# Fourier stage: one more depthwise tap of the second channel block on TensorE, one fewer on ScalarE

### What does this kernel compute?

```python
x = jnp.einsum('bchw,oc->bohw', x, w_in)                 # 64 -> 384 channels
xf = jnp.fft.rfft2(patches_8x8(x)) * fft_filter          # per channel and frequency
x = back_to_image(jnp.fft.irfft2(xf, s=(8, 8)))
x = lax.conv_general_dilated(x, w_dw, (1, 1), [(1, 1), (1, 1)], feature_group_count=384)   # depthwise 3x3
x1, x2 = jnp.split(x, 2, axis=1)
x = jax.nn.gelu(x1, approximate=False) * x2
return jnp.einsum('bchw,oc->bohw', x, w_out)             # 192 -> 64 channels
```

### Which lines change?

The second block of 128 channels has its first two taps on TensorE and two on ScalarE, in place of one and three. The tables below it follow from `N_PE`: `T_PE[1]` gets a second tap, `T_ACT[1]` loses it, and GpSimd adds two terms for that block. VectorE's taps are the same.

```diff
-    N_PE = (1, 1, 2)
+    N_PE = (1, 2, 2)
     ND = 5
     T_PE = [TAPS[:n] for n in N_PE]
     T_ACT = [TAPS[n:9 - ND] for n in N_PE]
```

### What does the profiler show before the change?

How to read it: one execution, slowest core, us unless ns; L and a number is a source line. 1 busy time by engine, 2 the same in 40 slices (tenths; PEclk the granted TensorE clock), 3 DMA queues, 4 the chain that set the end, 5 groups by cost and what they waited for, 6 DMA issues and landing times. The chain is left out here.

```text
span 20989.2 us, 183109 instructions
## 1 busy us (share of the span) xinstructions
PE 14861.7 (71%) x47074; PEld 5371.7 (26%) x47074; DVE 19418.5 (93%) x12666; ACT 11489.1 (55%) x12716; POOL 15404.5 (73%) x6584
## 2 busy tenths in 40 slices
PE   4886667666666666666666666666666668888885
PEld 2331222222222222222222222222222224444444
DVE  5778999999999999999999999999999979999996
ACT  1115555555555555555555555555555546666663
POOL 3766777777777777777777777777777759999991
PEclk8887777777777777777777777777777779999997
DMA  3224444444444444444444444444444421111113
GB/s 118 95 87 113 112 116 112 112 116 113 113 116 111 113 116 112 114 116 110 114 116 111 115 116 109 115 115 111 115 116 108 115 76 30 30 30 30 32 30 132
DMA packets 574458, 2089.44 MB, mean 100 GB/s; under 512 B 70785, under 2 KB 88051, under 8 KB 550067
## 3 DMA queue, kind: packets, MB, share of 16 engines
q1 hardware_dynamic: 569122, 2081.45, 39.6%
q10 hardware_dynamic: 5265, 7.14, 0.1%
HBM read 856.39 MB, written 158.18 MB: 48 GB/s over the span
## 5 line engine op out<-in xcount | busy, mean ns | idle before, releaser
L1287 POOL TENSOR_TENSOR prod<-h,c_bc 128x1024 f32<-128x1024 f32 x4096 | 9579.2, 2353 | 4060.9 <-PE py L992 3096.7
L1246 DVE TENSOR_TENSOR_SCAN h<-da,state,px 128x1024 f32<-128x1024 f32 x4096 | 9613.5, 2347 | 193.1 <-DVE px L1239 24.3
L1133 ACT ACTIVATE da<-d_bc,a_neg 128x1024 f32<-128x1024 f32 x4096 | 4673.9, 1147 | 4649.5 <-DVE h L1246 4615.1
L1239 DVE TENSOR_TENSOR px<-px,du_bc 128x1024 f32<-128x1024 f32 x4096 | 5046.2, 1232 | 358.1 <-PE px L925 139.3
L925 PE MATMUL px<-cf,bsel 32*128 32x512 f32 x4096 | 3107.6, 897 | 3164.8 <-DVE h L1246 3164.7
L992 PE MATMUL py<-prod,ysel 128*32 128x512 f32 x16384 | 2737.6, 801 | 1592.0 <-POOL prod L1287 1591.9
L1874 POOL TENSOR_TENSOR acc<-acc,ta 128x1024 f32<-128x1024 f32 (+1 forms) x1040 | 2426.8, 2343 | 393.7 <-DVE acc L1774 269.6
L925 PEld LDWEIGHTS px<-cf,bsel 32*128 32x128 f32 x4096 | 954.3, 256 | 4960.9 <-DVE h L1246 4005.3
L1774 DVE SCALAR_TENSOR_TENSOR p_c<-zb,w_dw,p_c 128x1024 f32<-128x1024 f32 (+1 forms) x1560 | 1987.0, 1274 | 42.4 <-PE p_c L1546 9.9
L992 PEld LDWEIGHTS py<-prod,ysel 128*32 128x32 f32 x16384 | 511.5, 132 | 3840.0 <-POOL prod L1287 2821.9
L1673 ACT ACTIVATE ta<-zb,w_dw 128x1024 f32<-128x1024 f32 (+1 forms) x1040 | 1171.2, 1131 | 357.0 <-POOL acc L1874 334.7
(11 more groups left out here) (219 smaller groups left out, 18304.0 us busy)
## 6 DMA issues: line engine op xcount, KB each, us to landing
d_bc<-delta SPq DMA_DIRECT2D x1024, 512.0 KB, 8.1
du_bc<-du SPq DMA_DIRECT2D x1024, 512.0 KB, 7.7
c_bc<-c_rows_dram SPq DMA_DIRECT2D x1024, 512.0 KB, 4.0
hx<-x_dram SPq DMA_DIRECT2D x252, 256.5 KB, 4.8
st_x<-in_x_dram SPq DMA_DIRECT2D x32, 1024.0 KB, 4.9
ax<-in_x_dram SPq DMA_DIRECT2D x64, 512.0 KB, 3.4
xr<-x_dram SPq DMA_DIRECT2D x64, 512.0 KB, 5.9
x_dram<-xo SPq DMA_DIRECT2D x64, 512.0 KB, 5.2
```

The lines of the kernel that those rows point to most:

```text
L1133: nc.scalar.activation(da[n % 4][:, :], d_bc[:, n % J, :], ACT.Exp, scale=a_neg[t.l][:, n:n + 1]).then_inc(da_done, 1)
L1239: nc.vector.tensor_tensor(out=x[:, :], in0=px[q % 2][:, :], in1=du_bc[:, j, :], op=ALU.mult).then_inc(m1_done, 1)
L1246: nc.vector.tensor_tensor_scan(h[:, n % 8, :], da[n % 4][:, :], x[:, :], state[:, 2 * t.l + t.b, n:n + 1], ALU.mult, ALU.add).then_inc(sca ...
L1287: nc.gpsimd.tensor_tensor(out=prod[j][:, :], in0=h[:, n % 8, :], in1=c_bc[q % 2][:, :], op=ALU.mult).then_inc(m2_done, 1)
```

### How long did it take before?

| | before |
|---|---|
| median of three runs | 20991.97 us (20986.7 to 20992.22) |
| the profiled execution | 20990.97 us, span 20989.2 us |
| 18000 to 19000 us: VectorE busy | 921.57 us |
| the same: GpSimd busy | 918.66 us |
| the same: TensorE busy | 834.14 us, granted clock 0.98 |
| the same: ScalarE busy | 652.91 us |

### What happened to the run time?

Slower: a run takes 0.89% more time than it did.

The kernel became slower: 21177.63 us, the median of six runs (21161.34 to 21187.46), against 20990.53 us for the kernel before, now also the median of six. The ratio is 1.0089, with a 95% interval of 1.0076 to 1.0102: 187 us more.

A forecast was written before the change was run, and what follows sets the result against it. VectorE was taken to pace the Fourier stage, waiting for TensorE. Added waits of 2.7 us a slot, 173 us in 64 slots, were cut to about two thirds, 112 us, giving 21104 us, range 21000 to 21190.

The forecast's parts named there:

- VectorE paces the stage: Steady Fourier stage: VectorE's taps run back to back; nearly all it loses is 65.7 us in 1000, waiting for TensorE's p_fr.
- A second tap costs 1.72 us on TensorE: TensorE's convolutions: one tap took 1.88 us, two 3.60, so two convolutions a slot grow by 1.72 us each.
- Before the seventh filter product all of it adds: At a slot's seventh filter product VectorE already waits 1.09 us, so all 1.72 us of the longer convolution adds.
- a slack of 0.73 us becomes a wait of 1.0: At a slot's first filter product, the longer convolution uses up 0.73 us of slack and leaves VectorE waiting 1.0 us.
- the upper sum: Added waits before the first and seventh filter products together: 2.7 us a slot, 173 us in 64 slots.
- part returns: A later VectorE finds later products ready and ScalarE, less held, places blocks earlier; about two thirds, 112 us, was kept.
- The strongest rival: p_fr waits are really ScalarE's, held by GpSimd; relief removes half, 107 us faster, to 20885 us; faster was given 0.14.

### Why was the prediction right on the side and low on the size?

The main cause: two TensorE convolutions in each of the Fourier stage's 64 slots take two taps in place of one, 3.60 us in place of 1.88, and VectorE waits for the TensorE products queued behind them. VectorE's idle time before its filter product grew from 273.5 to 461.4 us: 187.9 us, where the median time grew by 187. With the second TensorE tap added and no ScalarE tap taken away, the kernel took 21183.72 us; with the ScalarE tap taken away and none added, 20976.74 us, against 20989.0 for the kernel before in both. So the loss is in TensorE's half alone.

A smaller part of it is TensorE's clock. The two images of a strip make a pair of slots, and ahead of the first slot of a pair TensorE is idle for 3.5 us. The convolution behind that idle time often ran at a lower clock, in both kernels; it cost VectorE 0.74 us a pair before and 1.34 after. That is about 19 of the 189 us by which the waits at the filter products grew.

The forecast was 21104 us, in a range of 21000 to 21190. 21177.63 us came: 12 us inside the upper end, and a loss of 187 us where 112 was forecast. Point by point:

- *VectorE paces the stage and loses time only at the filter product, waiting for TensorE's product.* Right, and it is where the whole loss appeared.
- *A second tap costs 1.72 us on TensorE.* Right: 1.88 us became 3.60.
- *Before the seventh filter product all of it adds, in every slot.* In the first slot of each pair the wait went from 1.09 to 2.81 us, just 1.72. In the second there had been no wait, and it became 1.42: a slack of 0.30 us that the prediction, read from one slot, had not seen.
- *Before the first filter product a slack of 0.73 us becomes a wait of 1.0.* The second slot of a pair shows 0.96, and the first 0.90 wherever the clock stayed up. But the first shows 2.24 on average (0.74 before), as in 19 pairs of 24 the clock had fallen and the convolution took 5.40 us. The prediction missed this term; it was read from a pair in which the kernel before did not pay it.
- *Of the upper sum of 173 us part returns, and two thirds stay.* This is the step that failed: as good as nothing returned. The waits at the fifth, sixth and eighth products are the same to 0.01 us. At the third, 0.33 us came back in the first slot of a pair and 0.64 was added in the second, so they grew from 1.77 to 2.08 us a pair. The relief of ScalarE and GpSimd, which was to give part of it, was 12 us when made alone, with 1 inside the interval of the ratio. That the upper sum comes so near the 189 us of the waits is partly luck, as the clock and the third product, left out of it, are offset by the slack that it did not see.
- *The strongest rival: VectorE's waits are really ScalarE's, held by GpSimd, so that relief there makes the kernel 107 us faster.* With the ScalarE tap taken away and none added, ScalarE's wait for GpSimd fell from 97.5 to 50.6 us in 1000, but VectorE's wait for TensorE only from 273.5 to 262.9 us over the whole span. The rival is out.

Why did nothing return? Between VectorE's release of unit 1's convolution (the one ahead of the first product) and the eighth product, TensorE works through one queue, and its next product starts only when VectorE has emptied the single `p_f` buffer. A later VectorE therefore finds nothing ready ahead of time, and what goes beyond the slack is passed on whole. This is read from the code and the waits; a second buffer was not tried. Two runs fit it. With the same extra tap given to units 0 and 3 in place of 1 and 4 the kernel took 21090.23 us, 87 less: unit 0's convolution runs where TensorE is partly idle, and the clock stayed up there, about 43 of the 87 us. With unit 1's convolution moved behind the first product only 47 us came back, since 44 us of new wait appeared at the residual add, which needs a product behind the same convolution. About 25 of these 47 us are the clock as well, which fell in 8 pairs of 25 there.

The Trainium skill, Perfetto Trace Analysis, Optimization Strategy, advises to find the gaps on the engine that one is working on and to ask which instruction ends them. The trace agrees: GpSimd was 92% busy and ScalarE was held by it for 97.5 us in 1000, but of VectorE's 78 us of idle time 65.7 were ended by TensorE's product, and there the tap was paid for.

### What carries over to other kernels?

When work is moved between engines, ask whose gap the pacing engine has. Work added to the engine that ends the gap counts in full beyond the slack that is there; whether a second buffer would change that was not tried here. The same work cost 101 us in place of 187 in another place of the queue: look for the stretch in which the receiving engine waits for the pacing one. Read every kind of slot (here two), and several of each, since slack, waits and the clock differ from one to the next.

### What did the runs show of the hardware that was not expected?

TensorE's granted clock fell behind an idle time of 3.5 us, and not every time: a convolution of two taps (eight matmul records) took 5.40 us (granted clock 0.59 in its first 3.60 us) in 19 pairs of slots out of 24, and 3.70 us in the other five, behind the same idle time. With the convolution ahead made twice, which cut the idle time to 1.83 us, it took 3.70 us in every pair, and the kernel gained 42 us by doing more work. With the first product moved into that idle time, which left 2.69 us of it, the convolution still took 5.40 us or more in 8 pairs of 25. The Trainium skill, TensorE: Matmul & The Clock Gate, What's actually happening, says that the throttled clock is the default and that activity releases it. The trace agrees: after the 3.60 us at 0.59 the next 1.80 us of the same convolution had 0.87, and in the pair's second slot the same eight records, with no idle time ahead of them, had 1.00.
